# A graph network's last attention layer: one scan per softmax pass, the division moved behind the sums, index lists kept as integers

### What is the reference?

```python
h = jnp.maximum(_layernorm(x, axis=-1), 0.0)
# two relational layers; per edge: h[src] @ W[type], mean over (type, dst), relu between
x = x + _L0_gnn_ref(h, weights, roots, biases, edge_index, edge_type_8)
h = jnp.maximum(_layernorm(x, axis=-1), 0.0)
# attention layer, row = src, col = dst
h = (h @ weight).reshape(N, H, F)
e_src = jnp.einsum('nhf,hf->nh', h, att_src)
e_dst = jnp.einsum('nhf,hf->nh', h, att_dst)
alpha = e_src[row] + e_dst[col]
alpha = jnp.where(alpha >= 0, alpha, NEG_SLOPE * alpha)
amax = jax.ops.segment_max(alpha, row, num_segments=N)
ex = jnp.exp(alpha - amax[row])
denom = jax.ops.segment_sum(ex, row, num_segments=N)
alpha = ex / (denom[row] + 1e-16)
out = jax.ops.segment_sum(alpha[:, :, None] * h[col], row, num_segments=N) + bias
x = x + out
```

### Which lines change?

The softmax makes one scan per direction and repairs its result with the carry by one masked instruction (`scalar_tensor_tensor`); the masks are made once, ahead of the first stage's blocks. The maximum goes forward, then backward; the sum goes forward only. The slope of the leaky activation moves to where the scores are kept. The weights stay undivided; the sums go to a second tile `den`, and the third stage inverts a block's sums and multiplies its summed messages by them (the last edge of a node holds the whole sum, and it is this row that is written). In the third stage ScalarE scales three of four tiles. The index lists are int32 tiles from the start and are used directly, and the loops of the attention layer are unrolled. Tiles that hold nothing but padding are neither gathered nor scattered, in the relational layers' late gathers too.

```diff
-        key_c, gat_c, own_c, put_c = [sb(name, [P, TC]) for name in ("key_c", "gat_c", "own_c", "put_c")]
+        key_c = sb("key_c", [P, TC])
+        gat_c, own_c, put_c = [sb(name, [P, TC], i32) for name in ("gat_c", "own_c", "put_c")]
...
 # rgcn_edges
-                    for u in range(U):
-                        t = late[n] * U + u
+                    for t in range(late[n] * U, min((late[n] + 1) * U, TILES)):
+                        u = t % U
...
 # gat_scores, gpsimd
-                    pool.wait_ge(gidx_ready[s], j + 1)
...
-                    for side in range(2):
-                        for u in range(U):
+                    for side, nodes in enumerate((gat_c, own_c)):
+                        for t in range(b * U, min((b + 1) * U, TILES_C)):
                             nc.gpsimd.indirect_dma_start(
-                                xin[s][:, side * U + u, :], None, rows,
-                                bass.IndirectOffsetOnAxis(ap=gidx[s][:, side, u:u + 1], axis=0)).then_inc(gathered[s], 16)
-                pipeline(pool, GC, (0, gather))
+                                xin[s][:, side * U + t % U, :], None, rows,
+                                bass.IndirectOffsetOnAxis(ap=nodes[:, t:t + 1], axis=0)).then_inc(gathered[s], 16)
+                unrolled(GC, (0, gather))
...
 # gat_softmax
+        def carried(dve, n, of, back, op0, op1, neutral):
+            edge = slice(0, 1) if back else slice(FREE - 1, FREE)
+            v.tensor_copy(ends[:, n, :], of[:, :, edge].rearrange("p h o -> p (h o)")).then_inc(asked, 1)
+            dve.wait_ge(turned, 2 * n + 1)
...
+            v.tensor_tensor_scan(into[:, way], row_through[:, n, rows][:, way], ps[4][0:H, rows][:, way],
+                                 neutral, op0, op1).then_inc(asked, 1)
+            dve.wait_ge(turned, 2 * n + 2)
+            link(v.tensor_copy(carry[:, n, :], ps[5][0:PC, 0:H]))
+
         def vector(dve):
...
-            for _ in totals_vector(nc, dve, link, asked, turned, 1, ps, b[:, :, :], res[:, :, :], up, down,
-                                   tmp, small, rows, H, PC, True):
-                pass
-            v.tensor_tensor(a[:, :, :], a[:, :, :], res[:, :, :], ALU.subtract).then_inc(shifted, 1)
-            dve.wait_ge(exped, 1)
-            link(v.tensor_copy(b[:, :, :], a[:, :, :]))
-            for _ in totals_vector(nc, dve, link, asked, turned, 5, ps, b[:, :, :], res[:, :, :], up, down,
-                                   tmp, small, rows, H, PC, False):
-                pass
-            link(v.tensor_scalar(res[:, :, :], res[:, :, :], TINY, None, ALU.add))
-            link(v.reciprocal(res[:, :, :], res[:, :, :]))
-            v.tensor_tensor(a[:, :, :], a[:, :, :], res[:, :, :], ALU.mult).then_inc(asked, 1)
-            dve.wait_ge(turned, 10)
             for h in range(H):
-                cp = v.tensor_copy(score[:, h, :].rearrange("q (p c) -> q c p", c=U),
-                                   ps[4 + h][:, 0:TC].rearrange("q (c p) -> q c p", c=U))
-            link(cp)
+                dve.wait_ge(head_turned, h + 1)
+                last = v.tensor_tensor_scan(res[:, h, :], up_add[:, :], ps[h][0:PC, :], -NEG, ALU.add, ALU.max)
+            link(last)
+            carried(dve, 0, res, False, ALU.add, ALU.max, -NEG)
+            for h in range(H):
+                last = v.scalar_tensor_tensor(out=res[:, h, :], in0=left_add[:, :], scalar=carry[:, 0, h:h + 1], in1=res[:, h, :],
+                                              op0=ALU.add, op1=ALU.max)
+            link(last)
+            for h in range(H):
+                last = v.tensor_tensor_scan(low[:, h, ::-1], down_add[:, ::-1], res[:, h, ::-1], -NEG, ALU.add, ALU.max)
+            link(last)
+            carried(dve, 1, low, True, ALU.add, ALU.max, -NEG)
+            for h in range(H):
+                last = v.scalar_tensor_tensor(out=low[:, h, :], in0=right_add[:, :], scalar=carry[:, 1, h:h + 1], in1=low[:, h, :],
+                                              op0=ALU.add, op1=ALU.max)
+            link(last)
+            for h in range(H):
+                v.tensor_tensor(p[:, h, :], ps[h][0:PC, :], low[:, h, :], ALU.subtract).then_inc(shifted, 1)
+            for h in range(H):
+                dve.wait_ge(exped, h + 1)
+                last = v.tensor_tensor_scan(res[:, h, :], up, p[:, h, :], 0.0, ALU.mult, ALU.add)
+            link(last)
+            carried(dve, 2, res, False, ALU.mult, ALU.add, 0.0)
+            for h in range(H):
+                v.scalar_tensor_tensor(out=res[:, h, :], in0=from_left[:, :], scalar=carry[:, 2, h:h + 1], in1=res[:, h, :],
+                                       op0=ALU.mult, op1=ALU.add).then_inc(summed, 1)
+            for h in range(H):
+                dve.wait_ge(d_turned, h + 1)
+                v.tensor_scalar(den[:, h, :].rearrange("q (p c) -> q c p", c=U),
+                                ps[4 + h][:, 0:TC].rearrange("q (c p) -> q c p", c=U), TINY, None, ALU.add)
...
 # gat_edges, vector
                 def prepare(j, s, b):
...
-                    v.tensor_tensor(gs[s % 2][:, :, :].rearrange("p u (h f) -> p (u h) f", h=H), ...
+                    own_u = U - 1
+                    v.tensor_tensor(gs[s % 2][:, own_u, :].rearrange("p (h f) -> p h f", h=H),
+                                    gin[s][:, own_u, :].rearrange("p (h f) -> p h f", h=H),
+                                    share[:, :, b * U + own_u:b * U + U].to_broadcast([P, H, F]), ALU.mult).then_inc(part_scaled, 1)
+                    v.reciprocal(rden[s][:, :, :], den[:, :, b * U:(b + 1) * U]).then_inc(inverted, 1)
...
+                def divide(j, s, b):
+                    dve.wait_ge(last_ready[s], j + 1)
+                    dve.wait_ge(inverted, b + 1)
+                    after(dve, put[s], 16 * U * j)
+                    v.tensor_tensor(msg[s][:, :, :].rearrange("p u (h f) -> p u h f", h=H),
+                                    ps[2 + s % 2][:, :].rearrange("p (u h f) -> p u h f", u=U, h=H),
+                                    rden[s][:, :, :].rearrange("p h (u o) -> p u h o", o=1).to_broadcast([P, U, H, F]),
+                                    ALU.mult).then_inc(divided, 1)
+
                 def finish(j, s, b):
+                    dve.wait_ge(divided, b + 1)
                     dve.wait_ge(own_loaded[s], 16 * (j + 1))
...
+                    v.tensor_tensor(msg[s][:, :, :], msg[s][:, :, :], own[s][:, :, :], ALU.add).then_inc(msg_ready[s], 1)
...
-                pipeline(dve, GC, (0, lists), (1, prepare), (2, rows), (3, finish))
+                unrolled(GC, (2, divide), (0, prepare), (2, finish))
 # gat_edges, scalar
+                def scale(j, s, b):
+                    act.wait_ge(loaded[s], 16 * (j + 1))
+                    after(act, *two_before(prod, j, s))
+                    for u in range(U - 1):
+                        t = b * U + u
+                        for h in range(H):
+                            done = nc.scalar.activation(gs[s % 2][:, u, h * F:(h + 1) * F], gin[s][:, u, h * F:(h + 1) * F],
+                                                        ACT.Copy, scale=share[:, h, t:t + 1])
+                    done.then_inc(scaled[s], 1)
...
-                pipeline(act, GC, (0, copies))
+                unrolled(GC, (0, scale), (1, copies))
```

More of the change, by code:

```diff
@@ L35 @@
 TC = GC * U
+TILES_C = -(-E // P)
 RING = 4
@@ L174, in gnn_program @@
                 rgcn_edges(nc, phase, ps, ident, y_dram, out, W, 1, bias_bc, epsc, key_a, w_a, gat_i, put_i, rel_a, gate_a, early, spool)
-        score = sb("score", [P, H, TC])
+        score, den = sb("score", [P, H, TC]), sb("den", [P, H, TC])
         with (phase_semaphores(nc, ctx) as phase,
-              gat_softmax(nc, phase, chain_of, ps, ident, up_c, down_c, score) as softmax):
+              gat_softmax(nc, phase, chain_of, ps, ident, up_c, down_c, score, den) as softmax):
             gat_scores(nc, phase, ps, ident, out, g_tiles, o_tiles, wg, bias_bc, epsc, gat_c, own_c, score, softmax)
         with phase_semaphores(nc, ctx) as phase:
-            gat_edges(nc, phase, ps, ident, g_tiles, o_tiles, out, score, key_c, put_c)
+            gat_edges(nc, phase, ps, ident, g_tiles, o_tiles, out, score, den, key_c, put_c)
 @contextmanager
@@ L1230, in source @@
                 n = late.index(b)
-                return xin[n][:, :, :], (gathered[n], 16 * (U - FLIGHT if n == 0 else U))
+                return xin[n][:, :, :], (gathered[n], 16 * (len(range(b * U, min((b + 1) * U, TILES))) - (FLIGHT if n == 0 else 0)))
             n = first.index(b) - kept
@@ L1279, in _ @@
             def _(dve):
+                v.memset(xin[LR - 1][:, TILES % U:U, :], 0.0).then_inc(padded, 1)
+                dve.wait_ge(padded, 1)
                 for b in range(GA):
@@ L1388, in gat_scores, with landed_by @@
         hidT, gout = ring("hidT", [P, U2, D], 2), ring("gout", [P, U, D])
-        gidx = ring("gidx", [P, 2, U], RING, i32)
         stats = ring("stats", [P, U2, 6])
```

(128 more changed lines are left out.)

62 lines of the change are left out of this document (25 added, 37 removed).

### What does the profiler show before the change?

How to read it: one execution, slowest core, us unless ns; L and a number is a source line. 1 busy time by engine, 2 the same in 40 slices (tenths; PEclk the granted TensorE clock), 3 DMA queues, 4 the chain that set the end, 5 groups by cost and what they waited for, 6 DMA issues and landing times. The chain is left out here.

```text
span 4639.4 us, 66136 instructions
## 1 busy us (share of the span) xinstructions
PE 3082.0 (66%) x15675; PEld 2481.2 (53%) x15675; DVE 2648.6 (57%) x8849; ACT 1634.1 (35%) x3704; POOL 3159.8 (68%) x2785
## 2 busy tenths in 40 slices
PE   0136666766665499999666666367777777458886
PEld 0136665544444376666444444266666666447775
DVE  9987776544444288883433333144444444588886
ACT  3348887433343122222222222145555545300000
POOL 0046776887788776664788788777777777337776
PEclk9998888888888678888888888655555555579998
DMA  1037998445554489998434455333333333124443
GB/s 37 0 119 255 307 308 284 37 48 69 68 70 64 97 290 307 350 354 306 49 35 57 65 71 69 33 95 106 106 102 107 102 106 102 59 95 155 154 152 110
DMA packets 345407, 614.87 MB, mean 133 GB/s; under 512 B 63039, under 2 KB 168118, under 8 KB 344886
## 3 DMA queue, kind: packets, MB, share of 16 engines
q0 software_dynamic: 177856, 181.84, 22.8%
q1 hardware_dynamic: 135030, 345.64, 21.6%
q10 hardware_dynamic: 32256, 84.42, 5.4%
HBM read 344.53 MB, written 267.12 MB: 132 GB/s over the span
## 5 line engine op out<-in xcount | busy, mean ns | idle before, releaser
L1358 PE MATMUL ps<-e_Sw,e_hid 128*128 128x512 f32 (+3 forms) x1600 | 630.3, 551 | 491.0 <-ACT e_hid L1325 247.8
L1409 POOL DMA_INDIRECT s_xin<-out,s_gidx x784 | 744.3, 949 | 247.9 <-issue 225.8
L1358 PEld LDWEIGHTS ps<-e_Sw,e_hid 128*128 128x128 f32 x1600 | 360.7, 236 | 763.3 <-ACT e_hid L1325 271.8
L1263 POOL DMA_INDIRECT out<-e_msg,put_i x398 | 629.1, 1581 | 143.3 <-SPq L1253 81.1
L1263 POOL DMA_INDIRECT y_scratch<-e_msg,put_i x398 | 618.4, 1554 | 142.3 <-SPq L1253 86.0
L1299 DVE TENSOR_SCALAR e_Sw<-ps,key_a,w_a 128x512 f32<-128x512 f32 (+3 forms) x800 | 433.3, 604 | 456.3 <-PE ps L1350 456.1
L1616 POOL DMA_INDIRECT out<-g_msg,g_pidx x392 | 385.7, 984 | 251.1 <-DVE g_msg L1656 136.8
L1338 ACT ACTIVATE e_msg<-ps 128x512 f32<-128x512 f32 x200 | 119.3, 597 | 989.2 <-DMA out<-e_msg,put_i 582.9
L1441 DVE TENSOR_TENSOR s_hid<-s_xin,bias_bc 128x1024 f32<-128x1024 f32 x98 | 121.2, 1237 | 505.3 <-DMA s_xin<-out,s_gidx 505.3
L1485 PE MATMUL ps<-ident,s_hid 128*128 128x128 f32 x784 | 192.8, 428 | 272.2 <-ACT s_hid L917 272.2
L1493 PE MATMUL ps<-wg,s_hidT 128*128 128x128 f32 x784 | 305.4, 493 | 67.3 <-ACT s_hidT L1466 67.3
(11 more groups left out here) (300 smaller groups left out, 6778.3 us busy)
## 6 DMA issues: line engine op xcount, KB each, us to landing
d_xin<-in_x SPq DMA_DIRECT2D x98, 512.0 KB, 5.9
y_scratch<-d_yo SPq DMA_DIRECT2D x98, 512.0 KB, 3.9
d_xin<-y_scratch SPq DMA_DIRECT2D x98, 512.0 KB, 8.1
d_rin<-in_x SPq DMA_DIRECT2D x98, 512.0 KB, 5.7
out<-d_yo ACTq DMA_DIRECT2D x98, 512.0 KB, 7.1
spool_scratch<-d_grow SPq DMA_DIRECT2D x126, 256.0 KB, 6.7
e_back<-spool_scratch ACTq DMA_DIRECT2D x126, 256.0 KB, 2.8
o_scratch<-s_xin SPq DMA_DIRECT2D x98, 256.0 KB, 2.0
```

Source lines behind the costliest of these rows:

```text
L1263: nc.gpsimd.indirect_dma_start(target, bass.IndirectOffsetOnAxis(ap=put_i[:, t:t + 1], axis=0), msg[b % RING][:, t % U, :], None, compute_ ...
L1358: mm = nc.tensor.matmul(ps[2 + s % 2][:, u * P:GRP], hid[s % 2][:, u, :], Sw[s % 2][:, u, u * P:GRP], start=u == 0, stop=u == U - 1)
L1409: nc.gpsimd.indirect_dma_start(xin[s][:, side * U + u, :], None, rows, bass.IndirectOffsetOnAxis(ap=gidx[s][:, side, u:u + 1], axis=0)).th ...
```

### How fast was the old version?

| | us |
|---|---|
| median of 3 runs | 4663.81 |
| the profiled execution's own time | 4641.19 |
| its span | 4639.4 |
| busy GpSimd (POOL) / TensorE (PE) / VectorE (DVE) / ScalarE (ACT) | 3159.8 / 3082.0 / 2648.6 / 1634.1 |
| first and last gather of the attention layer start at | 3008.37, 3990.40 |
| first and last scatter of the attention layer start at | 4123.29, 4627.19 |

### What was predicted before the run?

GpSimd's issue of indirect transfers was taken to bound the outer stages, VectorE's softmax chain most of the wait between. 58 + 4 + 8 - 1 = 69 us less, from 4664 to 4595 us, range 4560 to 4625.

### Faster or slower?

The edit saved 1.2% of the run time.

The changed kernel takes 4604.88 us (median of 4 runs, 4601.91 to 4612.28) where the kernel before takes 4666.89 us (4 runs), so the medians differ by 62 us. The ratio of the means is 0.9877, 95% interval 0.984 to 0.9914; by it the gain is 57 us, and it may be 40 to 75. The profiled execution of before was among its quickest (4641.19 us), so the two traces differ by less, 38.1 us of span (4639.4 and 4601.3).

A forecast was written before the change was run, and what follows sets the result against it.

The forecast's parts named there:

- The softmax's saving: Between gathers and scatters: VectorE's chain from last score to last weight falls from 94 us to 36, 58 us less.
- the new chain: VectorE's work between last score and last weight after the change: scans, hand-overs, repairs, shift, sums, turning and waits, 36 us.
- a set of four scans: In the softmax between gathers and scatters: 4.6 us a set, eight sets before, three after, 14 us in all.
- a hand-over of carries: In the softmax between gathers and scatters: three hand-overs at 2.3 us each, 7 us in all.
- a set of repairs: In the softmax between gathers and scatters: three sets of repairs at 2.3 us each, 7 us in all.
- the sums out of PSUM: In the softmax between gathers and scatters: bringing the sums out of PSUM takes 3 us of the chain.
- the first message: Start of the last stage: the first message comes about 1 us later, taken off the gain.
- ScalarE's scalings as the way to a slower kernel: Last stage: twelve scalings at 0.5 us plus copy exceed GpSimd's 5.1 us, ending at 4713 us; slower kernel given 0.04.
- VectorE hidden behind four scatters: Last stage: VectorE needs 4.7 us a block, under the 5.1 us GpSimd takes for four scatters, so it stays hidden.
- Fewer transfers and no loops: Outer stages: fewer gathers and scatters give 4 us, loops and the first cast another 8 us.
- Two gathers and one scatter less: Outer stages: the transfers left out save 3.8 us, entered in the sum as 4.
- loops and casts: Outer stages: loops and the first cast may give back another 8 us, mostly at block edges.

### Why was the prediction right in its size and wrong in its outer stages?

The main cause of the 62 us (4666.89 to 4604.88) is the shorter softmax, and this is shown: with the old softmax put back into the changed kernel, all else kept (its last stage dividing by ones), the time was 1.0006 of the kernel before (0.9984 to 1.0028), where the changed kernel has 0.9877 and 0.9878 in two sittings.

**The softmax's saving, said to be 58 us: right.** From the last score to the last weight VectorE's chain took 94.1 us before (4009.66 to 4103.75) and takes 34.6 us now (4025.08 to 4059.64), 59.5 us less; the new chain had been estimated at 36 us, and the saving at 58. The terms held: a set of four scans 4.6 us, a hand-over of carries about 1.5 us (2.3 estimated), a set of repairs 2.74 (2.3), the sums out of PSUM 2.93 (3). From the last gather to the last score another 2.3 us went, probably because the scores are now multiplied ahead of the features, and the first message takes 0.5 us longer. Together GpSimd's wait between gathers and scatters fell by 61.3 us, from 131.95 to 70.63.

**ScalarE's scalings as the way to a slower kernel: didn't come.** The prediction feared 0.5 us for each of twelve small scalings and expected 0.32. A group of twelve took 2.65 us, 0.22 each, and with its copy ScalarE is far under the 5.1 us that four scatters take.

**VectorE hidden behind four scatters: right for throughput.** The prediction gave VectorE 4.7 us a block, under GpSimd's 5.1; it was busy 398.9 us of the 490 from 4100 to 4590, about 4.2 us a block, and waited for a scatter's landing in most blocks (68.7 us in sum).

**Fewer transfers and no loops, said to give 12 us back: wrong, and this is the step that failed.** Two gathers and one scatter less were to give 4 us, and loops and casts another 8. The second part was not there to be had: between two gathers GpSimd was idle 0.305 us on average before and after (238.6 us in 783 gaps, 238.0 in 781), and the scatters' gaps took 119.2 and 119.0 us. In the first part the prediction took the rate of GpSimd's transfers as fixed (949 and 984 ns, and 0.30 between two), so that less work on VectorE and fewer transfers could only help. But a gather or scatter that begins while VectorE runs an instruction with two tensors in SBUF is held until that is over. The timed runs agree that nothing came: the kernel with the old softmax has all of these savings and was at 1.0006, where 12 us less would be 0.9974, outside its interval.

In the changed kernel's first trace 87 of 782 gathers were long (over 0.96 us), by 29.8 us in sum (17 and 4.5 us before), 83 of them begun while the subtraction ran. In the last stage 57 scatters were over 1.0 us, and 56 of them began while the new sum of messages and own rows ran, which reads two SBUF tensors of 128x512:

```profile
4301.00 0.69 DVE L1728 TENSOR_TENSOR g_msg<-ps,g_rden 128x512 f32<-128x512 f32 x1 [1.02 <-DMA out<-g_msg,put_c]
4301.16 0.96 POOL L1698 DMA_INDIRECT out<-g_msg,put_c  x1 [0.30 <-issue]
...
4304.77 0.68 DVE L1736 TENSOR_TENSOR g_msg<-g_msg,g_own 128x512 f32<-128x512 f32 x1
4304.95 1.33 POOL L1698 DMA_INDIRECT out<-g_msg,put_c  x1 [0.30 <-issue]
```

The sum before read PSUM and made none long; the 53 of its stage all met the scaling that ScalarE now mostly does. Above 0.958 each, the long ones cost 16.9 us instead of 9.8. The division, which reads PSUM and one SBUF tensor, held none: 62 scatters began well within it (0.045 us or more behind its start, 0.15 or more ahead of its end), as the one at 4301.16, and none took over 0.97 us; of the 53 that lay so within the new sum each took over 1.0.

That it is a matter of phase, of where VectorE's instruction lies between two beginnings of GpSimd's, was tried from both sides. One copy of 128x1 ahead of the subtraction, 0.2 us more for VectorE in every block, left 4 long gathers in the changed kernel; the same copy in the kernel before gave 94 instead of 17. All eight profiles together (stretches in us, from the first to the end of the last):

| profiled | long gathers | stretch of gathers | stretch of scatters |
|---|---|---|---|
| kernel before | 17 | 983.0 | 504.9 |
| kernel before, copy ahead of the subtraction | 94 | 989.9 | 502.5 |
| changed kernel | 87 | 1005.7 | 510.5 |
| changed kernel, second profile | 36 | 990.0 | 511.9 |
| changed kernel, old softmax | 18 | 981.8 | 510.0 |
| changed kernel, last sum right behind the division | 35 | 987.8 | 504.8 |
| changed kernel, subtraction in one instruction | 22 | 988.0 | 511.2 |
| changed kernel, copy ahead of the subtraction | 4 | 976.3 | 510.9 |

The loss of some 5 to 7 us among the scatters stands in every profile of the changed order and goes when the sum is moved. The loss of 22.7 us among the gathers does not: four profiles have the changed kernel's very scores stage, and they lie between 981.8 and 1005.7 us. The changed kernel's subtraction mostly starts within 0.1 us of the beginning of a gather, so it differs from execution to execution who comes first: of 98 blocks it started within 0.1 us ahead of one in 62 in the first profile, in 38 in the second, and in 25 with the old softmax.

That the forecast sum came so close is in part luck: the softmax brought 61.3 us where 57 had been counted (58 less 1), which hid a third of the 12 us that did not come, and the rest is small beside the softmax.

The Trainium skill's page "SBUF — State Buffer", in "Who interferes with whom", says that a VectorE instruction with two SBUF inputs contends with a GpSimd instruction that reads SBUF, that the lock is exclusive, and that the order of issue decides who blocks. These traces agree where VectorE comes first: a gather 0.07 us behind a subtraction ended 0.83 us after it (3509.98 and 3510.81). The other way round little is blocked here: one 0.01 us ahead took its 0.95 us, and the subtraction took 0.72 us, 0.03 more than usual, and did not wait for the gather's end. The same section tells of a probe in which `tensor_tensor` did not stall a DMA; for these indirect transfers the traces show otherwise, with 83 gathers of 0.997 to 1.463 us that began within one, and the measurement decides.

What stays open: whether the change makes long gathers more frequent at all. The unchanged kernel before has a single profile (17 long gathers), the changed scores stage has four (18 to 87). Nor is the cost of the long gathers settled in timed runs: with one small copy ahead of the subtraction the changed kernel was 68.8 us under the kernel before, without it 57.7 and 62.0, in intervals that overlap.

### What carries over to other kernels?

A stage in which everyone waits for one serial chain is priced by adding its instructions from the timeline, and here such a sum came within 2 us (58 said, 59.5 measured); put your effort there. Where GpSimd's transfers are the limit, "hidden behind GpSimd" is not free for VectorE instructions with two SBUF inputs: look at where they start relative to GpSimd's beginnings, and read one operand from PSUM, let ScalarE do it, or move it into the gap. Before you credit or blame a change for 10 to 20 us in such a stage, count the long transfers in a second profile, of the kernel before as well. And before you count on shorter gaps, sum the gaps: here they were 0.305 us each with loops and without.

### What did the runs show of the hardware?

- A gather that began within a VectorE subtraction of two SBUF tensors, 0.045 us or more behind its start, ended 0.81 to 0.83 us after the subtraction's end (83 gathers of the changed kernel's trace); with a subtraction of 1.23 us it took up to 2.00 us instead of 0.944. Begun 0.00 to 0.044 us behind the start, 26 gathers took 0.94 to 0.95.
- Reading one SBUF tensor did not hold a gather in one kind of instruction and did in another: 52 gathers began well within a row of BATCH_NORM_STATS2 and none took over 0.953 us, but the one that began 0.16 us into a TENSOR_SCALAR of 98x512 (3007.20, 0.41 us) took 1.06 us.
- An added VectorE instruction of 0.15 us made a stage bound by GpSimd 5 to 29 us shorter (976.3 us beside 981.8, 987.8, 990.0 and 1005.7 in four profiles without it), and in the kernel before 6.9 us longer.
- A reciprocal of 98x2048 took 12.95 us, a product of the same size 2.29; one of 128x16 took 0.25. The 98 small inversions stand in a stage where VectorE waits 68.7 us for landings anyway; what they cost there was not tried alone.
- Twelve ScalarE scalings of 128x32 took 2.65 us in a row although the profile gives 307 ns for one.
